# Two chunks alternate on the first two weight blocks; the first group's one-hots and the late bias sums change places

### Which function is being tuned?

```python
k = einsum('bsd,ed->bse', x, Wk); v = einsum(..., Wv); r = sigmoid(einsum(..., Wr))
kv = k * v
def step(state, kv_t):                       # scan over the tokens
    return decay * state + kv_t, state + exp(time_first) * kv_t
a = einsum('bsd,ed->bse', r * wkv_seq, Wo)
x = layernorm(x + a)
# 8 experts, the best 2 by softmax of the router's logits
y = sum over the two: weight * (x @ W_expert.T + b_expert)
x = layernorm(x + y)
```

### What was edited?

Units (0,0), (1,0), (0,1), (1,1), (2,0), (2,1) in place of (0,0), (0,1), (1,0), (1,1), (2,0), (2,1), and the loads in that order. VectorE builds the first group's one-hots behind the last unit, and TensorE runs their matmul inside the output tile 13. The slots of the first group are computed with all three cuts in one instruction each, through the free buffer `mix`, and two small sums move from slots to places. The first two gathers are issued behind the last four expert loads. On VectorE the bias additions of tiles 8, 9 to 12 stand earlier among the combines.

```diff
-FIRST = [(c, ec) for c in range(3) for ec in range(PAIR)] + [(c, ec) for ec in range(PAIR, DC) for c in range(3)]
+FIRST = [(0, 0), (1, 0), (0, 1), (1, 1), (2, 0), (2, 1)] + [(c, ec) for ec in range(PAIR, DC) for c in range(3)]
@@ gpsimd
             wblock(0, 2)
-            for ec in range(1, PAIR):
-                for kind in range(3):
-                    wblock(ec, kind)
-            for c in (1, 2):
-                for i in range(4):
-                    xpiece(c, i, d_x[c])
+            for i in range(4):
+                xpiece(1, i, d_x[1])
+            for kind in range(3):
+                wblock(1, kind)
+            for i in range(4):
+                xpiece(2, i, d_x[2])
...
-            for j in range(2):
-                gather(j)
             expert(7, range(4, 8))
-            for j in range(2, NG + 2):
+            for j in range(NG + 2):
                 gather(j)
@@ tensor
                 for dc in range(DC):
+                    if i == 13 and dc == 3:
+                        inverse(0)
                     t.wait_ge(attn_done, UNITS.index((c, dc)) + 1)
...
-                if i == TA + 3:
+                if i == TA + 2:
                     t.wait_ge(inv_ev, 1)
...
             omm(11)
-            inverse(0)
             omm(12)
@@ vector, slots0(1)
-                    for k in range(3):
-                        step(tt(et(rcb), rk, per_exp(cbeg, SA + k * 8), ALU.is_ge))
-                        step(tt(et(rcb), et(rcb), per_exp(cend, SA + k * 8), ALU.mult))
-                        step(tt(rca[:, 0:n], rca[:, 0:n], rcb[:, 0:n], ALU.add))
+                    flat = mix[:, 0:6 * n].bitcast(F32)
+                    past = flat.rearrange("p (c e t) -> p c e t", c=3, e=8)
...
+                    step(tt(past, bass.AP(rcc, 0, [[16 * TA, 128], [0, 3], [nt, 8], [1, nt]]), by_cut(cbeg), ALU.is_ge))
+                    step(tt(past, past, by_cut(cend), ALU.mult))
+                    step(tt(flat[:, 0:n], flat[:, 0:n], flat[:, n:2 * n], ALU.add))
+                    step(tt(flat[:, 0:n], flat[:, 0:n], flat[:, 2 * n:3 * n], ALU.add))
+                    step(tt(rca[:, 0:n], rca[:, 0:n], flat[:, 0:n], ALU.add))
@@ vector, slots0(2)
-                    step(ts(move[:, 5:6], part1, 1.0, ALU.add))
-                    step(ts(move[:, 4:5], move[:, 0:1], 1.0 + EARLY, ALU.add))
@@ vector, places()
+                ts(move[:, 5:6], cend[:, 23:24], 1.0, ALU.add)
+                ts(move[:, 4:5], move[:, 0:1], 1.0 + EARLY, ALU.add)
@@ vector
             unit(NF + 13)
-            onehots(0)
             unit(NF + 14)
             norm(10)
             unit(NF + 15)
+            onehots(0)
+            norm(11)
             tables(0)
-            norm(11)
             norm(12)
...
-            for i in range(3):
-                combine(i)
+            combine(0)
+            combine(1)
             bias(8)
+            combine(2)
+            bias(9)
+            bias(10)
             combine(3)
-            for i in range(9, 13):
-                bias(i)
+            bias(11)
+            bias(12)
             combine(4)
             bias(13)
```

More of the change, by code:

```diff
@@ L853, in slots0, with by_cut @@
                     step(tt(et(rca), rk, per_exp(cbeg), ALU.add))
-                    for k in range(3):
-                        step(tt(et(rcb), rk, per_exp(cbeg, SA + k * 8), ALU.is_ge))
-                        step(tt(et(rcb), et(rcb), per_exp(cend, SA + k * 8), ALU.mult))
-                        step(tt(rca[:, 0:n], rca[:, 0:n], rcb[:, 0:n], ALU.add))
+                    flat = mix[:, 0:6 * n].bitcast(F32)
+                    past = flat.rearrange("p (c e t) -> p c e t", c=3, e=8)
+                    def by_cut(buf):
+                        return bass.AP(buf, SA, [[buf.shape[1], 128], [8, 3], [1, 8], [0, nt]])
+                    step(tt(past, bass.AP(rcc, 0, [[16 * TA, 128], [0, 3], [nt, 8], [1, nt]]), by_cut(cbeg), ALU.is_ge))
[3 more added lines that the diff above has]
+                    step(tt(rca[:, 0:n], rca[:, 0:n], flat[:, 0:n], ALU.add))
                 if part == 2:
```

### What did one profiled run look like?

One profiled execution on the slowest core, in us unless ns is written; L12 is line 12 of the kernel. 1 busy time (PEld: TensorE's weight loads), 2 busy tenths in 40 slices (PEclk: granted clock), 3 DMA queues, 4 the chain that ended last, 5 costly groups with the idle time before them and its releaser, 6 DMA issues.

```text
span 463.0 us, 9105 instructions; the slowest of 8 cores (452.5 to 463.0 us)
## 1 busy us (share of the span) xinstructions
PE 427.1 (92%) x2560; PEld 219.5 (47%) x2560; DVE 276.0 (60%) x596; ACT 242.8 (52%) x387; POOL 144.6 (31%) x201
## 2 busy tenths in 40 slices
PE   8779999999999999998799889989999969999981
PEld 3235555555555555554344445535444424455530
DVE  0247767767768577678786545620232983888672
ACT  1045445455436664666238765435444547578836
POOL 8992000000041010111315105264344524466220
PEclk9789999999999999999989979989999989999997
DMA  6999999999289994855598948253438435986564
GB/s 82 162 159 165 169 159 154 184 164 165 38 168 188 247 203 131 180 116 112 88 142 159 222 149 292 93 159 102 122 99 266 166 138 134 316 271 194 197 232 181
DMA packets 33100, 77.18 MB, mean 167 GB/s; under 512 B 5398, under 2 KB 7446, under 8 KB 33056
## 3 DMA queue, kind: packets, MB, share of 16 engines
q0 software_dynamic: 23152, 47.24, 54.2%
q1 hardware_dynamic: 9904, 29.38, 19.1%
HBM read 85.80 MB, written 23.33 MB: 236 GB/s over the span
## 4 chain that ended last, share of the span: by engine, by line
PE 63%; DVE 13%; DMA 9%; ACT 6%; issue 6%; POOL 1%; DVEq 1%; another core or an unknown queue 0%; ACTq 0%; POOLq 0%; SPq 0%
PE psP L402 28%; PE pr L528 22%; PE psY L425 7%; DMA W<-xh 5%; PE psX L489 3%; DMA xr<-xt 2%; DVE st L725 1%; DMA gb<-y_d 1%; PE psT L438 1%; PE psB L562 1%; DVE bns L739 1%; DVE X L706 1%; DVE z L1024 1%; DVE z L1022 1%; POOL W L277 1%
## 5 line engine op out<-in xcount | busy, mean ns | idle before, releaser
L402 PE MATMUL psP<-W 128*128 128x384 bf16 (+1 forms) x960 | 175.8, 344 | 10.0 <-DMA W<-xh 4.9
L528 PE MATMUL pr<-W,xsT 128*128 x624 | 147.9, 390 | 2.4 <-issue 2.3
L402 PEld LDWEIGHTS psP<-W 128*128 128x128 bf16 x960 | 93.8, 99 | 87.2 <-issue 19.8
L528 PEld LDWEIGHTS pr<-W,xsT 128*128 128x128 bf16 x624 | 60.1, 100 | 76.9 <-issue 16.7
L286 POOL DMA_DIRECT2D W<-we x64 | 34.4, 687 | 185.6 <-PE psP L402 185.3
L1234 ACT CAST yb<-pr 128x1024 bf16<-128x1024 f32 x39 | 39.4, 1009 | 70.4 <-PE pr L528 57.1
L1185 ACT ACTIVATE th<-psP 128x384 f32<-128x384 f32 (+1 forms) x40 | 20.4, 509 | 89.7 <-PE psP L402 88.5
L315 POOL DMA_INDIRECT y_d<-yb,ri x37 | 39.7, 1073 | 84.9 <-ACT yb L1234 64.9
L306 POOL DMA_INDIRECT xg<-x_d,gi x39 | 42.5, 1091 | 26.9 <-PE psX L489 10.2
L1228 ACT COPY xsT<-psX 128x1024 bf16<-128x1024 bf16 x39 | 39.6, 1017 | 1.9 <-issue 1.3
L425 PE MATMUL psY<-wob,X 128*128 128x512 bf16 x176 | 39.8, 379 | 0.0
(11 more groups left out here) (230 smaller groups left out, 394.1 us busy)
## 6 DMA issues: line engine op xcount, KB each, us to landing
W<-we POOLq DMA_DIRECT2D x64, 256.0 KB, 20.5
xr<-xt SPq DMA_DIRECT2D x16, 512.0 KB, 6.7
W<-wp POOLq DMA_DIRECT2D x24, 256.0 KB, 30.8
gb<-y_d SPq DMA_DIRECT2D x10, 512.0 KB
x_d<-X SPq DMA_DIRECT2D x16, 256.0 KB, 6.0
out<-z SPq DMA_DIRECT2D x8, 512.0 KB, 3.3
W<-xh POOLq DMA_DIRECT2D x16, 192.0 KB, 39.3
out<-X SPq DMA_DIRECT2D x6, 512.0 KB, 4.1
```

The costliest lines, as they stand in the source:

```text
L402: ins = t.matmul(psP[n % 4][:, 0:CHUNKS[c][1] * 128], wcol(ec, kind, dc), xcol(c, dc), start=(dc == 0), stop=(dc == DC - 1))
L528: ins = t.matmul(ps[:, h * 512:(h + 1) * 512], xsT[j % NX][:, dc * 128:(dc + 1) * 128], W[dc][:, bass.ds(col + 512 if h else col, 512)], s ...
```

### What were the times without the change?

| | |
|---|---|
| time before, median of 3 | 468.8 us (461.99 to 470.17) |
| profiled execution | 464.56 us, span 463.0 us on core 3 (cores 452.5 to 463.0) |
| PE busy | 427.1 us (92%) |
| DVE busy | 276.0 us (60%) |
| ACT busy | 242.8 us (52%) |
| chain that ended last | PE 63%, DVE 13%, DMA 9%, ACT 6%, issue 6% |
| DMA in this chain | W<-xh 5%, xr<-xt 2%, gb<-y_d 1% |
| one load of xr in this chain | 10.48 us, from 253.23 us |

### Faster or slower?

The edit saved 1.2% of the run time.

| | before | changed |
|---|---|---|
| median of 17 runs | 462.18 us | 457.1 us |
| lowest of them | 458.62 us | 454.19 us |
| span of the slowest core, profiled execution | 463.0 us | 452.6 us |
| spans of the cores, profiled execution | 452.5 to 463.0 us | 446.3 to 452.6 us |

The ratio of the two is 0.988, 95% interval 0.9844 to 0.9916. The medians differ by 5.1 us. The median of 468.8 us given above for the kernel before came from 3 runs, two of which are among the four longest of the 17; with 14 more it is 462.18 us. Ratios are taken from executions in which the clock of neither die was disturbed.

What follows compares the result with a forecast made beforehand. The prediction took TensorE to bound the kernel in all three places touched and counted its stalls: 0.5 us lost, 1 and 4.7 us gained, 5.2 us in all, giving 463.5 us, 8 in 10 between 457 and 468.5 us.

Steps and rivals of the forecast that it cites:

- the largest term of the forecast: Expert tiles: with one combine fewer ahead, the wait at tile 9's bias and the slow tile go, 4.7 us gained.
- a new short wait: Expert tiles: a wait at the bias of tile 10, about 0.5 us, taken off the 5.2 us of both losses.
- The last units: Matmuls at 232.17 us waiting 2.81 us for VectorE, late from the slots: about 1.4 us saved, 1 us counted as gained.
- the brake: Behind the last units: a tile load of 10.48 us in the chain lets little of the rest get through.
- the term of 1 us: Last units: the gain counted after the slots' estimated 1.4 us, the delayed first tables and the tile load.
- a tile load in the chain: Behind the last units and first tables: a load of 10.48 us that lets little of the rest through.
- The opening: Chunk 1's first unit: wait from 21.8 us to about 25 us, about 3 us against 2.33 us; 0.5 us lost in the sum.

### Why the forecast time missed although its difference nearly held

TensorE transposes each of the 39 tiles of gathered rows before it multiplies them by expert weights. Stages are named by the starts of these transpositions, counted from 0, and by the rank product, a small matmul of the routing ahead of the last units; they are medians over the 8 cores. A combine is VectorE's work on the two expert rows of one token tile.

- The time. The forecast took 5.2 us from 468.8 us, the median of three runs that ranged from 461.99 to 470.17 us, and said 463.5 us. The measured time is 457.1 us, 0.1 us inside the lower end of the range of 457.0 to 468.5 us. The step that failed is this base: over 17 runs the same kernel before has a median of 462.18 us, so against it 463.5 us meant slower, and the measured change was faster (ratio 0.988). Two of the three runs, 468.8 and 470.17 us, are among the four longest of the 17. The profiled execution that all durations came from had 464.56 us, already 4.2 us under that base. 462.18 less 5.2 is 457.0 us; that this meets 457.1 us so closely is in part luck, as the terms below missed singly.
- The main cause of the gain is that VectorE adds the late biases earlier, and this was the largest term of the forecast. TensorE waited 3.60 us at the bias of tile 9 until VectorE had finished three combines of 4.65 us, and ran the next expert tile in 5.28 us in place of 3.63 us. With the bias order alone the stage from transposition 23 to 38 went from 68.03 to 64.22 us, with the whole change but the old bias order it took 67.75 us, and with a fourth combine ahead 72.28 us, when the wait was 8.25 us. In the timed medians, taken in different sessions, less is seen of it: 3.1 us between the whole change with the old bias order and the whole change, 2.2 us for the bias order alone. The fourth combine cost 3.2 us (ratio 1.0068, interval 1.0027 to 1.0108).
- The size of this term was forecast at 4.7 us and measured at 3.8 us (alone) and 4.4 us (as part of the whole). The forecast left 0.5 us for a new short wait. There are 0.18 us for VectorE and then a pause of 0.9 to 1.3 us, and the tile behind is slow on some cores. On the slowest core, by which the kernel is timed, only 3.0 us came of it (67.87 us on core 3 before, 64.90 us on core 7 after).
- The slow tile. Windows of PE: us, busy time, granted clock, DMA share, GB/s. First core 3 of the kernel before, then core 0 and core 7 of the changed one:

```profile
366.00:371.00 5.00, 5.00 (x35) 1.00 0.36 114
371.00:374.80 3.80, 0.26 (x5) 1.00 0.59 215
375.80:381.00 5.20, 5.19 (x18) 0.67 0.31 99
381.00:386.00 5.00, 5.00 (x35) 1.00 0.15 52
```

```profile
371.30:375.00 3.70, 3.63 (x18) 1.00 0.34 99
```

```profile
372.70:378.30 5.60, 5.44 (x19) 0.70 0.40 117
```

  Behind the wait of 3.60 us the granted clock was 0.67 for the next tile, a mean over a part at 1.2 GHz and a part at 2.4 GHz: its first eight matmuls start 0.38 to 0.43 us apart, the later ones 0.21 to 0.24 us. Behind it the clock was 1.00 again. With the old bias order or the fourth combine the tile behind the wait was slow on every core of four profiled kernels, 32 of 32 (4.7 to 6.6 us). Behind the short pause of the new order it was slow on 11 of 32 (5.3 to 5.6 us) and took 3.7 to 3.9 us on the others. The Trainium skill, TensorE: Matmul & The Clock Gate, section "Part 1: The HAM clock gate (the "warmup" mystery)", says that the engine's clock is throttled by default and that activity releases it; the trace agrees, with 0.67 behind the idle stretch and 1.00 one tile later.
- The last units. The forecast said that VectorE was late from the slots and not from the one-hots, that the slots would save about 1.4 us, and that only 1 us would get through. The slots and what follows them brought output tile 10 forward by 3.5 us (25.8 to 22.31 us behind the rank product). On the slowest core of each kernel two waits for VectorE shrank, from 1.27 to 0.18 us and from 2.81 to 1.94 us, together by 2.0 us, more than the 1.4 us worked out for the slots; the other 1.7 us are the 16 matmuls behind the second wait, 4.44 us before and 2.76 us now, which the forecast left out. On the way to the first gathered tile 2.2 to 2.8 us of it were given back. By transposition 23 the gain is 157.1 - 155.45 = 1.7 us, means of four kernels with the old work (156.5 to 157.85 us) and of two with the changed one (155.39 and 155.51 us). So the brake was there, as the forecast said, but it acted on 3.5 us and not on 1.4 us, and the term of 1 us was too small.
- What takes it back was forecast as a tile load in the chain, and that is argued, not shown. Such a load still stands in the chain that ended last, 9.07 us from 248.90 us on core 7, in place of 10.48 us. With the one-hots moved back, the 2.28 us that TensorE waits behind them became 0.60 us, but the stretch did not shrink. With the last four expert loads issued later, tile 13 stopped waiting for its load (3.43 to 0.24 us) and tile 15 waited 5.94 us. In each order of loads that was measured, one of the last token tiles was waited for on all or nearly all cores. Whether this wait sets the floor of the stretch was not isolated.
- The opening. The forecast said that the wait for chunk 1's tokens would be about 3 us at 25 us, 0.5 to 1 us lost. The tokens let TensorE start at 23.7 us on the median core (25.2 us with the new opening alone), the waits were 0.8 to 2.6 us, and the later rank product is 0.6 us earlier, in a spread of 1.5 us between kernels with the same opening. The forecast let the wait begin at 21.8 us by the mean of 40 matmuls (10.32 us); on core 7 the 16 that were left took 6.13 us, most of them starting 0.43 us apart, and the wait began at 23.5 us. No loss was seen, and the gain is too small to be told from the spread.

In sum, 4.4, 1.7 and 0.6 us of the stages make 6.7 us on the median core, in single profiled executions; TensorE's last work ended 5.9 us earlier there (446.63 to 440.68 us), and the timed medians differ by 5.1 us. The forecast difference of 5.2 us came out although it held 4.7, 1 and a loss of 0.5 us: the terms missed by 0.3, 0.7 and 1.1 us, and part of what the stages gained did not reach the time. Why it did not stays open.

### What carries over to other kernels?

An engine that runs a fixed program holds a buffer for as long as the work it has ahead of the one short instruction that frees it: count whole jobs (here 4.65 us each) between the producer's hand-over and that instruction, and move the short instruction up until the wait is gone. Before subtracting a worked-out gain from a measured time, look at how far that time's own runs lie apart: here three runs put the base 6.6 us too high, more than the gain. And a stage that is measured on all cores in several kernels with the same code shows what a single pair of profiles cannot: a difference of 2 us in the opening was spread, one of 4 us at the biases was not.

### What was not expected of the hardware?

- Between the bias matmuls and the first expert matmul behind them, the changed kernel pauses 0.91 to 1.28 us on all 8 cores, although the wait before the bias was only 0.18 us. The profile puts it down to ScalarE's copy; on core 0 that copy ended at 370.98 us and the matmul began at 371.37 us, so something else may end it. It stays open.
- A pause that short was followed by a slow tile on 11 of 32 cores and not on the others, at the same place of the same code; on core 7 the granted clock over it was 0.70, and on core 0, where the tile took 3.71 us, it was 1.00.
- From 40 to 130 us, where TensorE runs without a pause, the granted clock was 1.00 on each of the 8 cores of the changed kernel, all running matmuls.
